# TensorE's loop: fewer waits, and register work placed behind the wide products

## The diff under test

Waits that another wait of the loop already implies are left out, or are asked once instead of once per iteration: `p0` (the first P of a block) is awaited in iteration 0 of a block alone (`first`), `s_xnT` once per block instead of at each up product, `s_hT` twice less in the up product, `s_mix` not at all in the down product. The values that the down product waits for are made ahead of `even` (`down_ahead`), and those of the up product, with the place of its slot in `xnT`, are made right behind the down product (`up_ahead`). `even` and `odd` make their register values once instead of once per half. The products themselves, their order and what they write stay as they are. The loop over block 0 calls the new `even` and `odd` with `first` true.

```diff
-            def p_ready(i, blk, g):
-                wait_apart(pe, met, (s_p[g], i), (s_p0[g], blk + 1))
-
-            def w_ready(n, g):
-                wait_apart(pe, met, (s_w[g], n))
-
-            def even(i, blk, lead=True, trail=True):
+            def even(i, blk, lead=True, trail=True, first=True):
+                n = i if isinstance(i, int) else pe.to_reg(i)
+                formed = None if not first else blk + 1 if isinstance(blk, int) else pe.to_reg(blk + 1)
                 for a, b in zip(LEAD, TRAIL):
+                    pe.wait_ge(*met)
                     if lead:
-                        p_ready(i, blk, a)
+                        wait(pe, s_p[a], n)
+                        if first:
+                            pe.wait_ge(s_p0[a], formed)
                     if trail:
-                        w_ready(i, b)
+                        wait(pe, s_w[b], n)
                     squares([(a, P, True)] * lead, [(b, W, False)] * trail)

-            def odd(i, blk):
+            def odd(i, blk, first=True):
+                n, later = (i, i + 1) if isinstance(i, int) else (pe.to_reg(i), pe.to_reg(i + 1))
+                formed = None if not first else blk + 1 if isinstance(blk, int) else pe.to_reg(blk + 1)
                 for a, b in zip(LEAD, TRAIL):
-                    w_ready(i + 1, a)
-                    p_ready(i, blk, b)
+                    pe.wait_ge(*met)
+                    pe.wait_ge(s_w[a], later)
+                    wait(pe, s_p[b], n)
+                    if first:
+                        pe.wait_ge(s_p0[b], formed)
                     squares([(b, P, True)], [(a, W, False)])
...
-            def up_here(q):
-                up(q, (q + EXPERTS - IDLE) >> 3, w1c, (s_wup, 16 * q + 16))
+            def up_ahead(q):
+                d = (q + EXPERTS - IDLE) >> 3
+                return pe.to_reg(16 * q + 16), pe.snap(d * BT)
+
+            def up_here(ahead):
+                loaded, place = ahead
+                pe.wait_ge(*met)
+                pe.wait_ge(s_wup, loaded)
+                for f in range(2):
+                    mm(bank[5 + f][:, 0:BT], w1c[:, f * 128:(f + 1) * 128], xnT[:, bass.ds(place, BT)]).then_inc(s_up, 1)
...
-            def down_here(p):
-                down(p, 0, w2c, (s_wdn, 16 * p + 16))
+            def down_ahead(p):
+                return pe.to_reg(2 * p + 2), pe.to_reg(16 * p + 16)
+
+            def down_here(ahead):
+                rows, loaded = ahead
+                pe.wait_ge(*met)
+                pe.wait_ge(s_hT, rows)
+                pe.wait_ge(s_wdn, loaded)
+                for f in range(2):
+                    ins = mm(bank[7][:, 0:BT], w2c[:, f, :], hT[:, 0, f, 0:BT], start=(f == 0), stop=(f == 1))
+                ins.then_inc(s_dn, 1)
...
             with pe.Fori(1, BLOCKS) as blk:
                 i = blk * ITERS
+                pe.wait_ge(*met)
+                pe.wait_ge(s_xnT, pe.to_reg(blk))
+                rows = down_ahead(i - BEGIN)
                 even(i, blk)
-                down_here(i - BEGIN)
+                down_here(rows)
+                place = up_ahead(i - BEGIN)
                 pieces(blk - 1, 0, 0)
                 odd(i, blk)
-                up_here(i - BEGIN)
+                up_here(place)
                 pieces(blk - 1, 0, 1)
                 with pe.Fori(1, ITERS) as k:
                     i = blk * ITERS + k
-                    even(i, blk)
-                    down_here(i - BEGIN)
+                    rows = down_ahead(i - BEGIN)
+                    even(i, blk, first=False)
+                    down_here(rows)
+                    place = up_ahead(i - BEGIN)
                     chosen(blk - 1, k, 0)
-                    odd(i, blk)
-                    up_here(i - BEGIN)
+                    odd(i, blk, first=False)
+                    up_here(place)
                     chosen(blk - 1, k, 1)
```

## What the kernel has to compute

```
h = patches(x) @ W + b
attn2 = softmax(q_l @ k_l.T)                # per head and sequence, 8 heads
z = attn2.T / (max row sum * max column sum)
for _ in range(6):                          # _moore_penrose_pinv
    xz = attn2 @ z
    z = 0.25 * z @ (13 I - xz @ (15 I - xz @ (7 I - xz)))
h = h + attention(layernorm(h))             # uses z, plus a 33-tap convolution of v
h = h + experts(layernorm(h))               # 8 experts, top 2 by a softmax gate
```

## Baseline

| what | value |
|---|---|
| median of 3 runs | 625.82 us (625.28 to 627.38) |
| the profiled execution | 623.25 us, its span 621.4 us |
| PE busy | 571.9 us, 92% of the span |
| DVE busy | 424.6 us, 68% |
| ACT busy | 316.8 us, 51% |
| POOL busy | 311.4 us, 50% |
| mean granted clock of PE | 0.988 of full speed |

### Profiler output for the unedited kernel

The page is one execution under the profiler, slowest core; times in us unless marked ns, Lnnn a source line. Parts: engine busy times, 40 slices in busy tenths (PEclk is TensorE's granted clock), DMA queues, the critical chain, the costliest instruction groups (busy, mean ns, idle before and its releaser), DMA issues.

```text
span 621.4 us, 39857 instructions
## 1 busy us (share of the span) xinstructions
PE 571.9 (92%) x16991; PEld 432.9 (70%) x16991; DVE 424.6 (68%) x1097; ACT 316.8 (51%) x663; POOL 311.4 (50%) x451
## 2 busy tenths in 40 slices
PE   1899999998889899999999999999999999989996
PEld 1677777777566667777777777777777777756663
DVE  4446666665267367588688688688788688577764
ACT  1356667666668357457457457457457457110000
POOL 2766776665067455565664665665665665100000
PEclk9979999999999899999999999999999999999999
DMA  2500000100000011122222122212222123123431
GB/s 61 143 23 10 8 12 12 29 2 2 3 4 1 21 36 34 58 58 65 52 58 68 49 57 67 50 59 66 51 57 68 49 58 70 45 47 100 108 87 36
DMA packets 35607, 29.27 MB, mean 47 GB/s; under 512 B 4108, under 2 KB 35044, under 8 KB 35556
## 3 DMA queue, kind: packets, MB, share of 16 engines
q1 hardware_dynamic: 30660, 24.52, 15.4%
q0 software_dynamic: 672, 2.12, 1.2%
q10 hardware_dynamic: 4224, 2.01, 1.2%
HBM read 27.07 MB, written 1.57 MB: 46 GB/s over the span
## 4 chain that ended last, share of the span: by engine, by line
PE 80%; DVE 8%; issue 6%; ACT 2%; POOL 1%; ACTq 1%; DMA 0%; DVEq 0%; POOLq 0%
PE bank L985 74%; PE bank L1030 3%; DVE hT L927 1%; DVE W L830 1%; POOL X L420 1%; DVE xnT L938 1%; ACT normT L524 1%; PE bank L1009 1%; ACT XT L553 1%; DVE P L840 1%; DVE topi L881 1%; PE bank L996 1%; PE bank L1158 1%; DMA bout_sb<-in_L_attn_b_out 0%; PE bank L1297 0%
## 5 line engine op out<-in xcount | busy, mean ns | idle before, releaser
L479 POOL TENSOR_TENSOR T<-Q,W 128x368 f32<-128x368 f32 x192 | 182.3, 969 | 156.4 <-issue 142.9
L629 ACT ACTIVATE Q<-P 64x368 f32<-64x368 f32 x384 | 195.3, 509 | 118.2 <-DVE P L840 105.4
L985 PEld LDWEIGHTS bank<-P 46*46 46x46 f32 x6144 | 152.3, 120 | 37.5 <-issue 33.6
L985 PE MATMUL bank<-P 46*46 46x46 f32 x6144 | 166.4, 206 | 5.3 <-DVE P L840 3.1
L985 PE MATMUL bank<-W 46*46 46x46 f32 x6144 | 165.1, 207 | 3.1 <-issue 3.1
L985 PEld LDWEIGHTS bank<-W 46*46 46x46 f32 x6144 | 149.1, 120 | 1.7 <-issue 1.6
L840 DVE SCALAR_TENSOR_TENSOR P<-T,bank 128x368 f32<-128x368 f32 x160 | 85.1, 532 | 41.8 <-PE bank L985 39.6
L830 DVE SCALAR_TENSOR_TENSOR W<-Q,bank 128x368 f32<-128x368 f32 x192 | 101.9, 531 | 15.3 <-PE bank L985 14.2
L985 PE MATMUL bank<-xnT,w1c 128*128 x168 | 63.1, 499 | 9.5 <-issue 9.4
L985 PE MATMUL bank<-hT,w2c 128*128 128x360 f32 x168 | 60.8, 485 | 1.7
L927 DVE SCALAR_TENSOR_TENSOR hT<-bank,b_sb,E 128x360 f32<-128x360 f32 x86 | 46.8, 586 | 10.0 <-PE bank L985 8.1
(11 more groups left out here) (140 smaller groups left out, 777.7 us busy)
## 6 DMA issues: line engine op xcount, KB each, us to landing
E<-wrow SPq DMA_DIRECT2D x43, 180.0 KB, 3.2
w2c<-in_L_ffn_w SPq DMA_DIRECT2D x42, 128.0 KB, 2.1
w1c<-in_L_ffn_w SPq DMA_DIRECT2D x42, 128.0 KB, 2.0
X<-wrow SPq DMA_DIRECT2D x21, 180.0 KB, 3.3
w_sb<-in_L_ffn_w POOLq DMA_DIRECT2D x2, 1024.0 KB, 7.5
pat<-in_x SPq DMA_DIRECT2D x24, 60.0 KB
out<-outb ACTq DMA_DIRECT2D x24, 60.0 KB
wqkv_sb<-in_L_attn_w_qkv ACTq DMA_DIRECT2D x1, 192.0 KB, 2.8
```

Of the source, the lines that this page charges most:

```text
L479: pool.tensor_tensor(out=T[g], in0=Q[g], in1=W[g], op=ALU.add).then_inc(s_t[g], 1)
L629: ins = act.activation(Q[g][to, :, :], P[g][fro, :, :], ACT.Copy, scale=T_IN)
L985: return pe.matmul(out, lhsT, rhs, start=start, stop=stop, skip_group_check=True)
```

## Expected

PE's own queue was taken to set the loop's pace, its sequencer being late. Gross 11.8 + 2.9 + 7.0 = 21.7 us, less 3.3 and 0.5, net 17.9: 608 us, range 602.5 to 616.

## On the chip

New time over old: 0.9704, so faster.

The changed kernel takes 607.61 us (605.18 to 611.33, six runs) against 625.7 us (621.86 to 627.38) for the kernel before, six runs on the same chip: a ratio of 0.9704, interval 0.9662 to 0.9745. The forecast was 608.0 us, 602.5 to 616.0. The profiled execution of the changed kernel is the longest of its six: 611.33 us, span 609.5, mean granted clock 0.978.

A forecast was written before the change was run, and what follows sets the result against it.

The forecast's parts named there:

- The late sequencer, and its lead of 0.1 us: PE's sequencer issues squares only 0.1 us ahead of the array, so waits and register work at loop boundaries delay PE.
- The up product, 11.8 us: Squares into up product: reaches the tail's speed, 1.62 instead of 1.90 us, saving 0.28 us in each of 42 iterations.
- bytes may still have to be made at L985: At the up product, the address may still need a record despite `snap`, making two records instead of one.
- the bound of 4 us: At the up product, two records instead of none could cost up to 0.1 us each time, 4 us in all.
- The down product, 2.9 us: Squares into down product: register work moves ahead and `s_mix` goes, saving 0.07 us 42 times.
- the halves, 7.0 us: Between halves of `even` and `odd`, iterations 1 to 5: fewer waits save 0.10 us at 70 boundaries; bounds 0 to 8.4.
- The head of the loop: Ahead of `even`, `down_ahead` adds one or two records, covered by the up product: costs nothing, 4 us if uncovered.
- What DVE takes back, 3.3 us: Iteration 5 waits for DVE's chain from iteration 4's down product, losing PE's 0.55 us gain there in six blocks.
- DVE becomes the bound of most of a block: Rival, chance 0.12: DVE's queue runs full from iteration 2, only iterations 0 and 1 gain: 6.3 us, 619.5 us.
- a second wait for DVE in iteration 2: Sign of being wrong: PE waits for DVE in iterations 2 or 3 as well; no size given.
- DVE and POOL on each other: Rival, chance 0.03: POOL's T overlaps DVE's gate and norm operations, 0.7 us more each; 626 us and above.
- The first block, 3.1 - 0.5 = 2.6 us: The first block gains like the others, less 0.5 us for one iteration, since first iterations wait for the first P.

The follow-up runs named there:

- e7: The changed kernel with the loop's up products reading a fixed tile of the weights, so no address is worked out at the product: 609.15 us.
- e6: The changed kernel with two long-met waits (down product's rows and weights) put back ahead of the loop's up product: 612.38 us.
- e1: The kernel before with the up product's part of the change alone: 617.1 us.
- e3: The kernel before with the down product's part of the change alone: 624.94 us.
- e2: The kernel before with the new waits of `even` and `odd` alone: 620.44 us.
- e4: The changed kernel with a light gate on DVE, marking the top two experts by one comparison with the second largest score: 600.22 us.
- e5: The kernel before with the light gate alone (top two experts marked by one comparison), PE's loop as before: 620.23 us.

## Review

### Why the prediction was right, point by point

**The sum.** The forecast's 17.9 us stands against 18.1 between the medians, and 2.55 us a block against 2.53 in blocks 2 to 7. Blocks 2 to 7 are shown by rows (15.2 us against 15.3). That the medians fit to 0.2 us is luck: their interval reaches from 16 to 21 us, and the first block, which was to give 2.6 us, is not shown to have given it. The lower end of the range is also 0.3 us off its own sum (608 - 1.4 - 3.8 is 602.8); nothing hangs on that.

**The late sequencer, and its lead of 0.1 us.** Right, and it can now be told as a balance. In the changed kernel the first record for an up product starts 0.12 us ahead of the last squares (364.75 against 364.87, by the records' starts). Two records and the way to the array take 0.11 + 0.08 + 0.06 = 0.25 us, so that the product could start 0.13 us behind the squares, and 0.13 us is what the array needs anyway: e7, with one record, has the same. A third record (e6) adds its 0.1 in full. The change did just enough; one record fewer would have brought nothing (e7), and one more costs some 3 us (e6).

The Trainium skill ("Advanced Engine Details and Errata", Engine Queue Depths) gives PE's queue 64 instructions and calls that "complicated with tiling". By it the lead over the squares would be some 0.35 us (an estimate from that page), and e6's extra record would have cost nothing; the runs disagree, with 0.1 us lost at every such product.

**The up product, 11.8 us.** Right: 0.28 us at a product went to zero, 1.45 us a block in e1 against 1.40. The step "bytes may still have to be made at L985" came true (the address stayed), and the bound of 4 us that hung on it did not apply.

**The down product, 2.9 us, and the halves, 7.0 us.** Right in mechanism. e3's 0.44 us a block stands against 0.35, e2's 0.86 against 0.80. Iteration 0 kept its gap (0.107 us in `even`, 0.07 in `odd`), as forecast.

**The head of the loop.** Squares follow the up product after 1.41 us, as before, so `down_ahead` is covered.

**What DVE takes back, 3.3 us.** Right in place, and its size is bounded only: the longer gate takes back 2.6 us by e4 and e5, and e4 shows that this is not all (below). The delay of iteration 5 is paid in four portions. The second half of `even` starts 0.18 us behind the first instead of 0.03, the down product 0.25 us behind the last squares instead of 0.13, and two more stand in PE's timeline (the idle time before an instruction and what ended it in brackets):

```profile
336.59 0.21 PE L985 MATMUL bank<-W 46*46 46x46 f32 x2
336.85 1.45 PE L985 MATMUL bank<-hT,w2c 128*128 128x360 f32 x4
...
338.79 0.47 PE L1234 MATMUL bank<-cn,wtF 120*8 120x120 f32 x3 [0.48 <-DVE wtF L901]
339.57 0.24 PE L985 MATMUL bank<-P 46*46 46x46 f32 x2 [0.32 <-DVE P L840]
```

Together 1.1 us, where the forecast's test said about 1. And in iteration 2 DVE's P comes just late for the second half of `odd` (0.15 to 0.19 us instead of 0.03, once a block). That second place is the mechanism of the rival "DVE becomes the bound of most of a block", at less than a tenth of its price (some 0.14 x 6 = 0.8 us of 11.5), and it is one of the prediction's own signs of being wrong, a second wait for DVE in iteration 2, come true in small. The light gate did not remove this one: e4 still has 0.19 us there, and as much between the halves of the `odd` of iteration 5. These two are up to 0.32 us a block more (2 x 0.16, an estimate), so that DVE takes back between 2.6 and 4.5 us in six blocks; the forecast's 3.3 lies within.

**DVE and POOL on each other.** Did not happen. DVE's L888 over the whole run, answering to the earlier trace rows:

```profile
L888 DVE TENSOR_TENSOR oh<-cn,topf x8: 182/184/903, 248.5 to 541.7; 120x24 f32<-120x24 f32 x8
```

The one long instance stands in block 1 in both kernels, and in both it lies on a T of POOL (before: L888 from 244.54 to 245.44 us, T from 244.43 to 245.40). So the rival's mechanism fits the rows, but the change did not bring it about in any other block.

**The first block, 3.1 - 0.5 = 2.6 us.** Not shown: loop block 1 takes 50.4 us in both executions. (The window that the earlier trace rows gives for it ends with the last up product, 3.8 us ahead of the block's end as it is cut here.) By iterations, each from the last squares ahead of its down product to those of the next, the change did pay: iterations 2 to 5 take 26.1 us instead of 28.05, and iteration 0 takes 0.2 us less. But iteration 1 takes 11.0 us instead of 8.9. The prediction took off 0.5 us for first iterations that "wait for the first P", and that reason does not hold. PE stops in the middle of a half, where no wait stands ahead of the squares, and the profile gives "issue". In the kernel before, in iterations 0 and 1:

```profile
210.13 0.20 PE L985 MATMUL bank<-W 46*46 46x46 f32 x1 [1.76 <-issue]
...
221.61 0.20 PE L985 MATMUL bank<-W 46*46 46x46 f32 x1 [0.61 <-issue]
```

and in the changed kernel:

```profile
213.37 0.24 PE L985 MATMUL bank<-P 46*46 46x46 f32 x2 [1.80 <-issue]
...
225.73 0.29 PE L985 MATMUL bank<-W 46*46 46x46 f32 x4 [1.72 <-issue]
```

Each of these four times a transfer of a DMA queue that the trace calls "instruction" starts 2.2 to 2.5 us before PE goes on. The view of DMA queues for the changed kernel shows one in 223 to 226 us, and none of this queue (q8) in blocks 2 to 7, where only another queue of that kind (q14) moves:

```profile
q8 instruction: 1, 0.02, 2.2%
```
```profile
q14 instruction: 15, 0.12, 0.2%
```

So PE seems to have waited for its own code, which it runs for the first time in this block. That is argued from the times; no run tests it.

Ahead of block 1 the changed kernel's execution lost 3.3 us more, 2.9 of them in the first stage, whose code is the same in both. Two windows of that stage and one that begins 20.5 us behind the start of loop block 1, first of the changed kernel, then of the kernel before:

```profile
155.00:158.00 3.00, 2.76 (x19) 2.10 (x10) 0.00 (x0) 1.32 (x4) 0.13 (x1) 0.61 0.00 0
158.00:161.00 3.00, 2.52 (x35) 1.86 (x36) 0.87 (x3) 1.67 (x7) 0.19 (x1) 0.50 0.03 5
...
227.25:237.25 10.00, 10.00 (x400) 8.10 (x399) 7.02 (x19) 4.55 (x9) 5.97 (x7) 0.83 0.14 41
```
```profile
155.00:158.00 3.00, 2.29 (x45) 1.84 (x42) 0.36 (x2) 1.70 (x4) 0.24 (x2) 1.00 0.00 0
158.00:161.00 3.00, 3.00 (x15) 1.50 (x9) 0.51 (x3) 1.83 (x12) 0.00 (x0) 1.00 0.03 5
...
224.00:234.00 10.00, 9.71 (x402) 7.32 (x401) 8.72 (x22) 4.07 (x8) 6.44 (x9) 1.00 0.13 40
```

The granted clock was half (1.2 of 2.4 GHz) where the kernel before had all of it: once before the loop, and once in block 1 behind the standstill that ended at 225.73 us. Such falls come and go between executions of one kernel: the six runs of the changed kernel reach from 605.18 us at a mean clock of 0.990 to 611.33 at 0.978. So of the 18.1 us between the medians, 15.2 are shown in blocks 2 to 7 by rows. The other 3 would lie ahead of block 2. There the two profiles show 1.9 us gained in iterations 2 to 5 of block 1 and more than that lost to a standstill and to the clock; what the first block gives as a rule stays open.
